# Applying the weight to A x, holding both operands as hi and lo, and a new order of the epilogues in a two-layer graph kernel

## The chip, the cores and the metric

The kernel runs on one core of a Trainium2 chip. The metric is the device time in microseconds, the median of several runs. Times inside an execution are counted from the start of the span of one profiled execution. The engines are TensorE (PE), VectorE (DVE), ScalarE (ACT), GpSimd (POOL) and SyncE (SP), which only issues DMAs here.

## What is computed

A is an 8192 x 8192 matrix of fp32, x is 8192 x 128. Layer 0 is a graph product with a residual and a normalisation, layer 1 uses the result X:

```python
xw    = x @ weight                               # 8192x128 @ 128x128
Vxw   = adj @ xw
scale = sum(d_list * filt * d_list, axis=0)      # one number per row
out   = adj @ (scale[:, None] * Vxw) + bias
x     = layernorm(x + out)                       # X
msg   = adj.T @ x
inv   = where(isinf(1 / H.sum(axis=0)), 0, 1 / H.sum(axis=0))   # H = adj
x     = layernorm(x + msg * inv[:, None])
```

## The kernel before

The kernel keeps the 128 features on the partitions of PSUM and streams A. A *unit* is 128 rows by 1024 columns of A (or of its transpose AT), 512 KB in fp32; a *block* is 8 units (1024 x 1024); a *chunk* is 1024 nodes, so there are 8 chunks. To keep fp32 precision with the faster fp32r matmuls each unit is split: ACT writes `hi` (L376, L380), its rounded copy; DVE writes `lo = raw - hi` (L456); PE adds three products per operand, hi with w_hi, hi with w_lo, lo with w_hi, each as two matmuls of 128x512 (L567): 6 matmuls a unit. The 128 x 128 weights of each unit, `w_hi` (ACT, L362) and `w_lo` (DVE, L444), are split again for every half block, whatever the stage. A unit that serves two operands at once (a *dual* unit) has 12 matmuls.

Stage 1 makes A(xw) chunk by chunk from AT: 64 blocks, of which 28 are dual, since AT(J, I) for J < I serves both A(xw) and A s, where s = scale * A(xw) of the chunks that are already done. Ten blocks of stage 2 (operand s alone) are woven into the last chunk of stage 1; the other 26 follow, in chunks of 3, 2, 6, 5, 4, 3, 2 and 1 blocks. Stage 3 multiplies A by X: 64 blocks, 8 chunks of 8. In all there are 164 blocks or 1312 units, 9216 matmuls of 128x512.

During chunk 0 of stage 1, x is loaded in 8 pieces (L277), each transposed by PE (L614, 8 instructions) and multiplied by the weight (L624, 16 records), with ACT copying each result (L417, L421). Both operands live in `features`.

After each chunk comes an epilogue, hung on quarters of the next blocks: ACT copies the sum out of PSUM (L390, L393, L395), PE turns it (L602), DVE adds or scales (L491 to L511); in stages 2 and 3 DVE takes statistics (`bn_stats`, L521), POOL works out the factors (L319 to L334: ten small operations, the first one L319) and ACT normalises in two halves (L401). In program order ACT's first half comes 6 units after DVE's last statistics (stage 3: unit 25 after the end of the chunk against unit 19), while ACT itself may run up to 8 units ahead of PE. In stage 1 the epilogue turns two sums (main and side, 16 transposes), and before each chunk but the first two matmuls of zeros (L591) clear the side sum.

Buffers: `raw` has 8 slots (stage 3 takes 8 more, in `partial`); a load waits until DVE has made lo from the unit before it in its slot (L292). `hi` has 8 slots, `lo` 4. A slot of hi and lo is free when PE is done with its unit. Repeated stretches are loops (`Fori`), one body of stage 3 holding two chunks.

Of the kernel before, what the change touches and what calls it, by code (L numbers as in the profile page):

```python
# [7 lines left out]

# [7 lines left out]
BF16 = mybir.dt.bfloat16  # L26
# [5 lines left out]
P = 128  # L32
CHUNK = 1024
BANK = 512
HALVES = CHUNK // BANK
TILES = CHUNK // P
UNIT_TILES = 1
UNITS = TILES // UNIT_TILES
UNIT = UNIT_TILES * CHUNK
HALF = UNITS // 2  # L40
QUARTER = UNITS // 4
LO_RING = UNITS // 2
EPS = 1e-5
LARGEST_WITHOUT_INVERSE = 2.0 ** -128


def build(nc, x, A, AT, d, filt, weight, bias, out):
# [4 lines left out]
    assert NC % 2 == 0 and NC >= 8  # L52


    A_units = A.rearrange("(j u k p) i -> j u p k i", u=UNITS, k=UNIT_TILES, p=P)
    AT_units = AT.rearrange("(j u k p) i -> j u p k i", u=UNITS, k=UNIT_TILES, p=P)
# [3 lines left out]
    def first_block3(I):  # L60

        return NC * NC + NC * (NC + 1) // 2 + NC * I

    with ExitStack() as ctx:
        def sb(name, shape, dt=F32):
            return ctx.enter_context(nc.sbuf_tensor(name, shape, dt))
# [3 lines left out]


        features = sb("features", [P, 2, N])

        partial = sb("partial", [P, N])
        raw = sb("raw", [P, UNITS, UNIT])

        assert N >= UNITS * UNIT
        slots = [raw[:, :, :], partial[:, 0:UNITS * UNIT].rearrange("p (u n) -> p u n", u=UNITS)]
        hi = sb("hi", [P, UNITS, UNIT], F32R)
        lo = sb("lo", [P, LO_RING, UNIT], F32R)  # L80

        HB = TILES // 2 * P
        w_hi = sb("w_hi", [P, 2, 2, HB], F32R)
        w_lo = sb("w_lo", [P, 2, 2, HB], F32R)
        turn = sb("turn", [P, CHUNK])
        rows = sb("rows", [P, TILES, P])
# [12 lines left out]
        zeros = sb("zeros", [P, BANK], BF16)  # L99
        stats = sb("stats", [P, TILES, 6])  # L100
# [3 lines left out]
        rstd = sb("rstd", [P, TILES])  # L104
        half_rstd = sb("half_rstd", [P, TILES])
        minus_half = sb("minus_half", [P, TILES])
        shift = sb("shift", [P, TILES])


        main = [ctx.enter_context(nc.psum_tensor(f"main{p}", [P, HALVES, BANK], F32)) for p in range(2)]  # L110
        side = [ctx.enter_context(nc.psum_tensor(f"side{p}", [P, HALVES, BANK], F32)) for p in range(2)]

        main.append(side[0])

        x_loaded = [sem(f"x_loaded{c}") for c in range(NC)]
        small_loaded = sem("small_loaded")
        w_loaded = sem("w_loaded")
        consts_ready = sem("consts_ready")
        CONSTS = 6
        x_turned = sem("x_turned")  # L120
        x_turn_ready = sem("x_turn_ready")
        xw_summed = sem("xw_summed")
        xw_ready = sem("xw_ready")
        side_zeroed = sem("side_zeroed")
        scale_step = sem("scale_step")
        raw_loaded = [[sem(f"raw_loaded{s}_{u}") for u in range(UNITS)] for s in range(2)]
# [7 lines left out]
        released = sem("released")  # L134
        stored = sem("stored")
        rows_free = sem("rows_free")
        residual_added = sem("residual_added")
# [3 lines left out]
        scaled = sem("scaled")  # L141
        normed = sem("normed")
        deg_step = sem("deg_step")

        block = ctx.enter_context(nc.Block())


        x_turned_bank = side[1][:, :, :].rearrange("p h n -> p (h n)")
        xw_bank = main[1][:, :, :].rearrange("p h n -> p (h n)")

        XW_AHEAD = 2

        def walk(eng, work, epilogue, xw=None):

            def chunk1(I):


                par, B = I % 2, NC * I

                def single(J, B, hooks={}):
                    work(1, I, J, B, par, False, hooks)  # L170

                def dual(J, B):
                    work(1, I, J, B, par, True, {})


                lead = 3 if I == 1 else 1
                for k in range(lead):
                    single(I + k, B + k, epilogue(1, I - 1, I - 1, 1 - par, B)[0] if k == 0 else {})
                pairs = min(NC - I - lead, I)
                with eng.Fori(0, pairs) as k:  # L180
                    dual(k, B + lead + 2 * k)
                    single(I + lead + k, B + lead + 1 + 2 * k)
                if I + lead + pairs < NC:
                    with eng.Fori(I + lead + pairs, NC) as J:
                        single(J, B - I + pairs + J)
                if pairs < I:
                    with eng.Fori(pairs, I) as J:
                        dual(J, B + NC - I + J)

            def last_chunk1():  # L190


                B = NC * (NC - 1)
                work(1, NC - 1, NC - 1, B, 1, False, epilogue(1, NC - 2, NC - 2, 0, B)[0])
                work(1, NC - 1, 0, B + 1, 1, True, {})
                work(1, NC - 1, 1, B + 2, 1, True, {})

                def three(k):
                    work(1, NC - 1, 2 + k, B + 3 + 3 * k, 1, True, {})
                    work(2, 0, k, B + 4 + 3 * k, 0, False, {})  # L200
                    work(2, 1, 1 + k, B + 5 + 3 * k, 2, False, {})

                three(0)
                with eng.Fori(1, NC - 3) as k:
                    three(k)
                return B + 3 * (NC - 2)

            for J in range(NC):
                work(1, 0, J, J, 0, False, xw(J) if xw else {})
            for I in range(1, NC - 1):  # L210
                chunk1(I)
            B = last_chunk1()

            kind, chunk, left = 1, NC - 1, 1
            late = {}
            for I in range(NC):
                acc = 2 if I == 1 else I % 2
                hooks = epilogue(kind, chunk, NC + I - 1, left, B)
                first_J = I + (NC - 3 if I < 2 else 0)
                peeled = min(NC - first_J, 3)  # L220
                left_over = {u: hook for group in hooks[peeled:3] for u, hook in group.items()}
                for k in range(peeled):
                    work(2, I, first_J + k, B + k, acc, False, {**late, **hooks[k]})
                    late = {}
                if first_J + peeled < NC:
                    with eng.Fori(first_J + peeled, NC) as J:
                        work(2, I, J, B - first_J + J, acc, False, {})
                B += NC - first_J
                kind, chunk, left, late = 2, I, acc, left_over

            def chunk3(I, par, kind, late={}):
                B = first_block3(I)
                hooks = epilogue(kind, I - 1 if kind == 3 else NC - 1, 2 * NC + I - 1, 1 - par, B)

                def pair(k, even_hooks, odd_hooks):

                    n, F = NC // 2 * I + k, first_block3(0)
                    even, odd = (0, F + n + 1, 2), (1, n - 1, 2)
                    if isinstance(n, int) and n < 2:
                        even = (0, F + 2 * n, 1)  # L240
                        odd = (0, F + 1, 1) if n == 0 else (1, 0, 0)
# [427 lines left out]
```

## Time and profile before

| | |
|---|---|
| median of 3 runs | 2302.13 us (2299.97 to 2302.27) |
| span of the profiled execution | 2298.1 us |
| PE, busy share of the span | 95% |
| DVE | 80% |
| ACT | 70% |
| POOL | 8% |
| mean granted TensorE clock | 0.978 |
| bytes moved by DMA, mean rate | 697.99 MB, 304 GB/s |

The profiled execution's own time is not given apart from its span; the median of the runs lies 4.0 us above that span. A busy share says little here, since matmuls overlap in the records: what counts is how far apart they start. The stretches of the span differ in what ends their waits, so they are read one by one.

### The profile page before, as it was taken

What the parts mean: (1) busy time and instruction counts of PE and PEld (TensorE: products, weight loads), DVE (VectorE), ACT (ScalarE), POOL (GpSimd) and SP (SyncE); (2) the same over time, 40 slices, a digit from 0 to 9 for tenths busy, and PEclk for the clock granted to TensorE, in tenths of its full rate; (3) what the DMA queues carried; (4) which work ended last, traced back from release to release, by engine and by line L of the source; (5) the groups of instructions that cost most, each with busy time, mean ns of one, the idle gap of its engine ahead of it and who ended that gap; (6) DMA issues with size and microseconds to landing.
All of it is one profiled execution on the core that took longest, in us unless ns stands there. A gap on an engine that the chain in (4) does not pass through costs nothing.

```text
span 2298.1 us, 34465 instructions
## 1 busy us (share of the span) xinstructions
PE 2193.1 (95%) x9678; PEld 1801.4 (78%) x9678; DVE 1834.1 (80%) x1819; ACT 1617.9 (70%) x2329; POOL 173.6 (8%) x178
## 2 busy tenths in 40 slices
PE   8999999999999999999998999879999999999996
PEld 7888888888888888888886877658787777778775
DVE  6888696877666656687797988779898898989986
ACT  7888685766555545575686887767787687777875
POOL 0000000000000000000003112220202102021020
PEclk9999999999999999999998999899999999999998
DMA  9999797877776767688897998889998999999993
GB/s 342 341 343 340 257 352 244 295 269 264 232 256 202 252 192 221 215 306 279 277 375 259 384 342 320 283 302 391 331 390 320 373 360 327 372 337 379 362 327 134
DMA packets 199102, 697.99 MB, mean 304 GB/s; under 512 B 21441, under 2 KB 30017, under 8 KB 198977
## 3 DMA queue, kind: packets, MB, share of 16 engines
q1 hardware_dynamic: 197392, 692.21, 84.9%
q0 software_dynamic: 1152, 4.19, 0.5%
q8 instruction: 44, 0.72, 0.1%
q14 instruction: 82, 0.66, 0.1%
q10 hardware_dynamic: 432, 0.20, 0.0%
HBM read 692.32 MB, written 4.19 MB: 303 GB/s over the span
## 4 chain that ended last, share of the span: by engine, by line
issue 89%; POOL 7%; DMA 2%; ACT 1%; POOLq 0%; ACTq 0%
POOL var L319 5%; DMA out<-rows 2%; POOL half_rstd L329 1%; ACT rows L401 1%; ACT hi L380 0%; POOL mean L331 0%; POOL var L326 0%; POOL spread L323 0%; POOL var L324 0%; POOL spread L321 0%; POOL mean L320 0%; POOL rstd L332 0%; POOL shift L334 0%; ACT features L401 0%; ACTq L370 0%
## 5 line engine op out<-in xcount | busy, mean ns | idle before, releaser
L456 DVE TENSOR_TENSOR lo<-raw,hi 128x1024 fp32r<-128x1024 f32 x1064 | 1261.4, 1222 | 339.6 <-PE side L567 263.1
L567 PE MATMUL main<-hi,w_hi 128*128 128x512 f32 x2512 | 796.2, 399 | 71.0 <-ACT hi L380 63.0
L567 PE MATMUL main<-lo,w_hi 128*128 128x512 f32 x2512 | 786.8, 395 | 0.0
L567 PE MATMUL main<-hi,w_lo 128*128 128x512 f32 x2512 | 786.1, 395 | 0.0
L567 PEld LDWEIGHTS main<-hi,w_hi 128*128 128x128 f32 x2512 | 474.7, 191 | 180.1 <-ACT hi L380 73.0
L362 ACT ACTIVATE w_hi<-features 128x512 fp32r<-128x512 f32 (+3 forms) x328 | 230.5, 703 | 501.8 <-PE side L567 336.4
L567 PEld LDWEIGHTS main<-lo,w_hi 128*128 128x128 f32 x2512 | 477.0, 191 | 106.6 <-DVE lo L456 7.1
L380 ACT ACTIVATE hi<-raw 128x1024 fp32r<-128x1024 f32 x552 | 548.8, 1046 | 16.6 <-DMA raw<-AT 8.9
L567 PEld LDWEIGHTS main<-hi,w_lo 128*128 128x128 f32 x2512 | 479.6, 191 | 101.8
L376 ACT ACTIVATE hi<-raw 128x1024 fp32r<-128x1024 f32 x512 | 533.7, 1047 | 0.9 <-DMA raw<-AT 0.7
L456 DVE TENSOR_TENSOR lo<-partial,hi 128x1024 fp32r<-128x1024 f32 x248 | 288.7, 1222 | 45.7 <-ACT hi L380 44.9
L444 DVE TENSOR_TENSOR w_lo<-features,w_hi 128x512 fp32r<-128x512 f32 (+1 forms) x328 | 255.1, 778 | 49.3 <-ACT w_hi L362 38.5
L319 POOL TENSOR_TENSOR var<-stats 128x8 f32<-128x8 f32 x16 | 114.2, 7140 | 2067.7 <-DVE stats L521 2067.7
L380 ACT ACTIVATE hi<-partial 128x1024 fp32r<-128x1024 f32 x248 | 245.4, 1044 | 0.0
L567 PE MATMUL side<-hi,w_hi 128*128 128x512 f32 x560 | 172.7, 390 | 0.0
L567 PE MATMUL side<-hi,w_lo 128*128 128x512 f32 x560 | 172.6, 390 | 0.0
L567 PE MATMUL side<-lo,w_hi 128*128 128x512 f32 x560 | 172.5, 390 | 0.0
L567 PEld LDWEIGHTS side<-hi,w_lo 128*128 128x128 f32 x560 | 105.1, 188 | 21.8
L567 PEld LDWEIGHTS side<-lo,w_hi 128*128 128x128 f32 x560 | 105.1, 188 | 21.8
L567 PEld LDWEIGHTS side<-hi,w_hi 128*128 128x128 f32 x560 | 105.1, 188 | 21.8
L376 ACT ACTIVATION_READ_ACCUMULATOR hi<-raw (+1 forms) x512 | 95.2, 186 | 0.0
L401 ACT ACTIVATE features<-rows,shift,rstd 128x128 f32<-128x128 f32 x64 | 26.2, 480 | 68.6 <-POOL shift L334 68.6
(58 smaller groups left out, 342.1 us busy)
## 6 DMA issues: line engine op xcount, KB each, us to landing
raw<-AT SPq DMA_DIRECT2D x800, 512.0 KB, 4.9
raw<-A SPq DMA_DIRECT2D x264, 512.0 KB, 5.5
partial<-A SPq DMA_DIRECT2D x248, 512.0 KB, 5.5
partial<-x SPq DMA_DIRECT2D x8, 512.0 KB, 7.0
out<-rows POOLq DMA_DIRECT2D x8, 512.0 KB, 5.6
d_sb<-d ACTq DMA_DIRECT2D x1, 96.0 KB, 2.4
filt_sb<-filt ACTq DMA_DIRECT2D x1, 96.0 KB, 4.5
w_sb<-weight SPq DMA_DIRECT2D x1, 64.0 KB, 2.2
```

The costliest lines, as they stand in the source:

```text
L319: pool.tensor_tensor(var4[:, :], even[:, :, 2], odd[:, :, 2], ALU.add)
L329: pool.tensor_tensor(half_rstd[:, :], var4[:, :], minus_half[:, :], ALU.pow).then_inc(factor_step, 1)
L362: act.activation(w_hi[:, half, ops, :], features[:, ops, bass.ds(J * CHUNK + half * HB, HB)], ACT.Copy).then_inc(w_hi_ready, 1)
L376: done = act.activation(hi[:, u, part], slots[which][:, u, part], ACT.Copy, accum_out=deg_parts[:, I, at])
L380: act.activation(hi[:, u, :], slots[which][:, u, :], ACT.Copy).then_inc(hi_ready, 1)
L401: done = act.activation(to, rows[:, t, :], ACT.Identity, bias=shift[:, t:t + 1], scale=rstd[:, t:t + 1])
L444: dve.tensor_tensor(w_lo[:, half, ops, :], features[:, ops, bass.ds(J * CHUNK + half * HB, HB)], w_hi[:, half, ops, :].bitcast(F32), ALU.s ...
L456: dve.tensor_tensor(lo[:, u % LO_RING, :], slots[which][:, u, :], hi[:, u, :].bitcast(F32), ALU.subtract).then_inc(lo_ready, 1)
L567: done = pe.matmul(into[n][:, b, :], weights[2 * w + op][k], tile[:, k * CHUNK + b * BANK:k * CHUNK + (b + 1) * BANK], start=start and k = ...
```

## The change

- The weight is applied after the product: A x is summed, copied out by ACT, and PE multiplies it by the weight in place of turning it (`turn_rows`, 8 matmuls of 128x128 for a chunk in stage 1). The 64 transposes of x and the 64 products with the weight ahead of stage 1 go, and so do their copies. x stays in `x_sb`, and is loaded again into `kept` in stage 2 (8 loads of 512 KB from ACT's queue) as the residual.
- The side sum is kept unturned, by one ACT copy with the bias, and added ahead of stage 2's turning; its 8 transposes a chunk go, and so do the zeros (the first matmul into it starts the sum).
- s and X are split once per chunk into `op_hi` and `op_lo`, and PE reads its weights from there in stages 2 and 3. Only x is still split for each half block, in stage 1.
- lo is written in place over raw. The ring has 10 slots in stage 1 and 18 after it (the room of x), and a slot is free when PE is done with its unit. hi has 4 slots in stage 1 and 6 after it.
- Everything is unrolled in Python: no `Fori`, and every wait is on a constant. SP's first load is a unit of AT, then x's first piece; the weight is loaded from ACT's queue.
- The steps of the epilogues are put at pairs of units after the end of the chunk, further apart. In stages 2 and 3 the statistics come in two parts, and ACT's normalisation comes 10 units after the last of them in program order. The stats, the factors and the PSUM accumulators have more buffers (two, two and four). In stage 3 scaling and residual are one operation for each tile, and the result is stored in two halves.

```diff
-                act.activation(w_hi[:, half, ops, :],
-                               features[:, ops, bass.ds(J * CHUNK + half * HB, HB)], ACT.Copy).then_inc(w_hi_ready, 1)
+                act.activation(w_hi[:, part], x_sb[:, J * CHUNK + half * BANK:J * CHUNK + (half + 1) * BANK],
+                               ACT.Copy).then_inc(w_hi_ready, 1)
...
+        raw = nc.alloc_sbuf_tensor_at("raw", [P, NEAR + FAR, CHUNK], F32, offset=begin)
+        lo = nc.alloc_sbuf_tensor_at("lo", [P, NEAR + FAR, CHUNK], F32R, offset=begin)
...
+            def wait_for_slot(n):
+                if slot_before[n] is not None:
+                    sp.wait_ge(unit_done, slot_before[n] + 1)
+                elif slot_of[n] >= NEAR:
+                    sp.wait_ge(w_lo_ready, 2 * x_split_of_chunk[slot_of[n] - NEAR] + 2)
...
+        if e.kind == 1:
+            at("act", e.after + 1, "copy_out", m)
+            at("pe", e.after, "turn", m)
+            at("dve", e.after + 3, "scale_rows", m)
+            at("act", e.after + 4, "split_hi", m)
+            at("dve", e.after + 5, "split_lo", m)
+        elif e.kind == 2:
+            at("act" if e.chunk == 0 else "dve", e.after + 2, "add_up", m)
+            at("pe", e.after + 2, "turn", m)
+            at("act", e.after + 4, "reload", m)
+            at("dve", e.after + 7, "add_rows", m)
+            at("dve", e.after + 9, "statistics", (m, 0))
+            at("dve", e.after + 10, "statistics", (m, 1))
+            at("act", e.after + 15, "normalize", (m, 0))
+            at("act", e.after + 17, "normalize", (m, 1))
+            at("act", e.after + 18, "split_hi", m)
+            at("dve", e.after + 20, "split_lo", m)
+        else:
...
+            at("act", e.after + 2, "copy_out", m)
+            at("pe", e.after + 1, "turn", m)
+            at("dve", e.after + 4, "add_rows", (m, 0))
+            at("dve", e.after + 5, "add_rows", (m, 1))
+            at("dve", e.after + 7, "statistics", (m, 0))
+            at("dve", e.after + 8, "statistics", (m, 1))
+            at("act", e.after + 13, "normalize", (m, 0))
+            at("act", e.after + 15, "normalize", (m, 1))
...
+            def turn_rows(m):
+                e = ends[m]
+                pe.wait_ge(turn_ready, m + 1)
...
+                for t in range(TILES):
+                    columns = turn[:, t * P:(t + 1) * P]
+                    if e.kind == 1:
+                        done = pe.matmul(rows_of(e.acc)[:, t, :], columns, w_sb[:, :], start=True, stop=True,
+                                         skip_group_check=True)
+                    else:
+                        done = pe.transpose(rows_of(e.acc)[:, t, :], columns, ident[:, :])
```

Here `e.after` counts pairs of units; `at(engine, pair, step)` puts a step behind that pair in the engine's program.

## Rows read from the trace of the kernel before

**Rows 1.** Windows by stage: us, busy by engine (instructions), clock, DMA share, GB/s.
```profile
16.50:122.50 106.00, 105.73 (x544) 89.39 (x544) 90.12 (x83) 92.59 (x166) 0.00 (x0) 1.00 1.00 349
122.50:1161.00 1038.50, 1038.50 (x4639) 860.17 (x4639) 755.63 (x675) 661.19 (x1117) 0.00 (x0) 1.00 0.80 267
1161.00:1497.00 336.00, 307.91 (x1323) 249.63 (x1321) 287.34 (x324) 259.27 (x316) 67.40 (x61) 0.95 0.89 326
1497.00:2279.00 782.00, 732.45 (x3136) 594.75 (x3136) 694.09 (x724) 595.02 (x716) 100.52 (x97) 0.97 0.92 343
```

**Rows 2.** Timeline of PE in stage 3: start, duration, instruction; 18 pairs from first to last.
```profile
2059.65 0.62 PE L567 MATMUL main<-hi,w_hi 128*128 128x512 f32 x2
...
2067.36 0.62 PE L567 MATMUL main<-lo,w_hi 128*128 128x512 f32 x2
```

**Rows 3.** Waits by engine: waited-for, us in total, times, longest.
```profile
ACT features L401 <- POOL shift L334: 68.6, 8, 9.3
ACT rows L401 <- POOL shift L334: 68.5, 8, 9.4
DVE w_lo L444 <- issue: 9.4, 2, 4.8
```

**Rows 4.** Timeline of all engines, first epilogue of stage 3; last POOL chain.
```profile
1632.52 7.99 POOL L319 TENSOR_TENSOR var<-stats 128x8 f32<-128x8 f32 x1 [97.87 <-DVE stats L521]
1632.95 4.63 DVE L456 TENSOR_TENSOR lo<-raw,hi 128x1024 fp32r<-128x1024 f32 x4
1637.49 0.68 DVE L444 TENSOR_TENSOR w_lo<-features,w_hi 128x512 fp32r<-128x512 f32 x1
1638.10 2.35 DVE L456 TENSOR_TENSOR lo<-partial,hi 128x1024 fp32r<-128x1024 f32 x2
1644.14 1.65 ACT L401 ACTIVATE rows<-rows,shift,rstd 128x128 f32<-128x128 f32 x4 [8.06 <-POOL shift L334]
1646.79 1.22 PE L567 MATMUL main<-hi,w_hi 128*128 128x512 f32 x2 [4.17 <-ACT hi L380]
1647.80 1.06 PE L567 MATMUL main<-hi,w_lo 128*128 128x512 f32 x2
...
2285.34 0.20 POOL L319 TENSOR_TENSOR var<-stats 128x8 f32<-128x8 f32 x1 [57.34 <-DVE stats L521]
```

**Rows 5.** Groups by line: count, busy us, mean ns of one, idle before.
```profile
L319 POOL TENSOR_TENSOR var<-stats 128x8 f32<-128x8 f32 x16 | 114.2, 7140 | 2067.7 <-DVE stats L521 2067.7
...
L521 DVE BATCH_NORM_STATS2 stats<-rows 128x6 f32<-128x128 f32 x128 | 27.6, 283 | 0.1
```

**Rows 6.** Timeline of PE at the products with the weight in chunk 0.
```profile
71.80 1.95 PE L624 MATMUL main<-w_sb,turn 128*128 128x128 f32 x16
73.50 0.71 PE L567 MATMUL main<-hi,w_hi 128*128 128x512 f32 x2
```

**Rows 7.** Timeline of PE at the start, at chunk 1 and its epilogue.
```profile
16.52 0.73 PE L567 MATMUL main<-hi,w_hi 128*128 128x512 f32 x2 [1.79 <-DVE w_lo L444]
...
122.54 0.61 PE L591 MATMUL side<-zeros 128*128 128x512 bf16 x2
...
123.44 0.63 PE L567 MATMUL main<-hi,w_lo 128*128 128x512 f32 x2
...
128.46 1.03 PE L602 MATMUL side<-ident,rows 128*128 128x128 f32 x8
...
130.12 0.71 PE L567 MATMUL main<-hi,w_hi 128*128 128x512 f32 x2
```

**Rows 8.** DMA issues of the page: count, KB each, median us to landing.
```profile
raw<-AT SPq DMA_DIRECT2D x800, 512.0 KB, 4.9
```

**Rows 9.** Windows of 10 and 20 us: the last two columns are DMA share and GB/s.
```profile
50.00:60.00 10.00, 10.00 (x59) 8.65 (x57) 8.90 (x9) 7.82 (x16) 0.00 (x0) 1.00 0.99 309
...
2060.00:2080.00 20.00, 20.00 (x90) 16.58 (x89) 20.00 (x21) 15.95 (x19) 0.00 (x0) 1.00 1.03 410
```

**Rows 10.** Timeline of ACT: four splits in a row.
```profile
1151.02 3.89 ACT L380 ACTIVATE hi<-raw 128x1024 fp32r<-128x1024 f32 x4
```

More of the change, by code:

```diff
@@ L19 @@
+from collections import namedtuple
 from contextlib import ExitStack
@@ L57, in build, with at @@
+    x_split_of_chunk = {blocks[b].J: x_turn[b] for b in x_blocks}
+    A_pairs = A.rearrange("(j k p) i -> j p k i", k=UNITS, p=P)
+    AT_pairs = AT.rearrange("(j k p) i -> j p k i", k=UNITS, p=P)
     x_chunks = x.rearrange("(c t p) f -> c p t f", t=TILES, p=P)
     out_chunks = out.rearrange("(c t p) f -> c p t f", t=TILES, p=P)
-    def first_block3(I):
-        return NC * NC + NC * (NC + 1) // 2 + NC * I
+    steps = {}
+    def at(engine, pair, what, which):
+        steps.setdefault((engine, pair), []).append((what, which))
@@ L581, in work @@
-            def work(phase, I, J, B, acc, dual, hooks, slot=None):
-                first = isinstance(J, int) and J == (0 if phase == 3 else I)
-                if first:
-                    n = NC * (phase - 1) + (0 if phase == 2 and I == 1 else I)
-                    if not is_first(n):
-                        pe.wait_ge(released, n)
-                    if phase == 1 and not (isinstance(I, int) and I == 0):
-                        for b in range(HALVES):
-                            pe.matmul(side[acc][:, b, :], zeros[:, 0:P], zeros[:, :], start=True, stop=False,
-                                      skip_group_check=True)
-                multiply(phase, J, B, acc, dual, hooks, first)
@@ new lines, in multiply, with operands @@
+            def multiply(into, weights, tile, start):
+                for h in range(HALVES):
+                    done = pe.matmul(psum[into][:, h, :], weights, tile[:, h * BANK:(h + 1) * BANK],
+                                     start=start, stop=False, skip_group_check=True)
+                return done
+            def operands(b, u):
+                kind, I, J, acc, side, first = blocks[b]
+                at = slice(J * CHUNK + u * P, J * CHUNK + (u + 1) * P)
+                own = (acc, w_hi[:, u * P:(u + 1) * P], w_lo[:, u * P:(u + 1) * P])
+                held = (side if kind == "xs" else acc, op_hi[:, at], op_lo[:, at])
+                return (own, held) if kind == "xs" else (own,) if kind == "x" else (held,)
@@ L643 @@
+            for pair in range(last_step):
+                if pair < n_pairs:
+                    b, u = pair // PAIRS, 2 * (pair % PAIRS)
+                    work(b, (u,))
+                    work(b, (u + 1,))
+                for what, which in steps_at("pe", pair):
+                    turn_rows(which)
 def kernel(x, adj, L0_gnn_d_list, L0_gnn_weight, L0_gnn_filt, L0_gnn_bias):
```

710 lines of the change are left out of this document (340 added, 370 removed).

## The prediction

> **What bounds the kernel now.** I read the views from coarse to fine. The windows by stage show what each stretch costs and whether PE is full [rows 1]: chunk 0 of stage 1 and its end take from the start to 122.5 us, the rest of stage 1 with ten blocks of stage 2 1038.5 us with PE busy throughout, the other 26 blocks of stage 2 336 us, stage 3 782 us, and a tail of 19.1 us is left to the end of the span (2298.1). The last two stages have PE idle for 28 and 50 us, and a lower clock besides.
>
> The timeline of PE gives the pace: 17 pairs of matmuls from 2059.65 to 2067.36, so 0.2268 us a matmul and 1.361 us a unit of six [rows 2]. At that pace 9216 matmuls are 2090 us of the 2298. With 0.83 us for eight transposes (half of the 1.66 us between 128.46 and 130.12 [rows 7]), stage 2's 208 units and 8 epilogues make 283.1 + 6.6 = 290 us, and stage 3's 512 units and its 7 inner epilogues 696.8 + 5.8 = 703 us. So 46 us are lost in stage 2 and 79 in stage 3; little is lost in stage 1.
>
> The waits name the place: ACT's normalisation waits for POOL 16 times, up to 9.4 us, 137 us in all [rows 3]. The timeline of one epilogue shows why POOL is late [rows 4]. Its first operation starts at 1632.52. With DVE empty, at 2285.34, the same operation takes 0.20 us; here it lasts 7.99 us and ends at 1640.51, just when DVE's unbroken train of lo and w_lo (4.63, then 0.68 and 2.35 us) runs out. The 16 of them are busy for 114.2 us [rows 5]: 15 last 5.1 or 8.0 us, each to the end of such a train. So POOL doesn't get in while DVE goes on without a gap, DVE goes on until ACT stops feeding it, and ACT stops because it waits for POOL. The rest of POOL's chain is 3.6 us (1640.51 to 1644.14). Then come ACT's 1.65 us and a new hi; PE has been idle 4.17 us, and its pairs are 0.85 to 1.0 us apart where they were 0.45: the granted clock falls to the lower of its levels, 1.2 GHz, for some 3 us, and costs half of that.
>
> The Trainium skill ("SBUF — State Buffer", "Who interferes with whom") says that a DVE instruction with two SBUF inputs and a GpSimd instruction that reads SBUF exclude each other for one instruction, by issue order. By it POOL would enter behind one lo, within 1.2 us; the row shows it held behind seven DVE instructions, so the row decides. By the page's rule the stall term below would be 4 us in place of 18.
>
> **Chunk 0 and the start.** Out go the 64 transposes of x and the products with the weight, 1.70 us for each piece's products [rows 6] and 0.83 for its transposes, seven pieces after the start: 17.7 us of PE. The first piece stands ahead of everything: PE starts at 16.52 [rows 7]. In the changed kernel it needs x's first piece (some 7.5 us, for a unit of AT is issued before it), one w_hi and one w_lo: about 9. PE alone would be done at 9 + 64 x 1.361 = 96 us. But DMA then ends last: 64 units and 8 pieces of x must land. At 410 GB/s [rows 9] a unit takes 524,288 / 410,000 = 1.28 us. A piece of x lies in 512-byte rows and costs more: the window from 50 to 60 us moved 3.09 MB with one piece in it and full queues [rows 9]; less the piece, 2.57 MB at 410 is 6.3 us, which leaves 3.7 for it at most. The queues' share there is 0.99 against 1.03 in the full window, so 9.6 us of the ten are at that rate, and I take 3.3. So 2 to the first byte (an estimate, below the 4.9 to landing [rows 8]), 82, 26, and 2.3 for the last hi and lo: 112 us, a gain of 10.5. Bounds: 96 (PE's own end, if x is cheap) and 116 (3.7 a piece).
>
> **The rest of stage 1.** PE is full before [rows 1], so only PE's own work counts. The zeros go: 122.54 to 123.44 is 0.90 where a pair takes 0.454, so 0.45 in each of seven chunks, 3.1 us. Sixteen transposes (1.66) become sixteen records of the product with the weight (1.70): nothing. PE now turns after two units, not four: ACT makes the unit's hi behind the last product (1.05), then copies (1.0), 2.1 against 2.7 us, so no wait. DVE needs 1.14 us a lo (4.63 for four, less one's 1.22, over three) and 0.61 for w_lo (1637.49 to 1638.10 [rows 4]) each four units: 1.29 against 1.361. ACT needs 0.95 for a hi (3.89 for four, likewise [rows 10]), 0.1 for its sum and 0.14 of w_hi: 1.2. Four slots of hi leave ACT 4.1 us to PE's next need against 1.05 to 1.7. A slot of raw is now held until PE is done; from there to its next hi are 10 - 4 = 6 units, 8.2 us, against a landing of 4.9 [rows 8]. Nothing is late, and the stage keeps 1035.4.
>
> **Stages 2 and 3.** The split of the weights goes, 0.61 of DVE in four units: 1.14 a unit, 0.22 below PE's pace, where it was 0.07 below. An epilogue adds, in stage 3, eight tile operations (not shown before; 0.2 us each like bn_stats, 27.6 / 128 [rows 5], and 0.3 as the other end, that operation's own 283 ns) and eight bn_stats: 3.3 us of DVE in four steps. Between them it regains 0.22 a unit, so its arrears after the last statistics (unit 17) are 1.4 us, and gone six units later. ACT needs the factors only after unit 27. POOL therefore gets its gap, at the latest when DVE has made lo 27, at 22 x 1.361 + 2.25 = 32.2 us after the chunk's end; with 3.8 of POOL, 1.65 and 1.05 of ACT hi 28 is there at 38.7, and PE wants it at 28 x 1.361 + 0.8 = 38.9. At worst some tenths are lost: I take 0.5 a chunk, 4 us. DMA runs at 524,288 / 1.361 = 385 GB/s and 6 for the stores, under 410.
>
> In stage 2 the steps are 5.1 us of DVE an epilogue (three of 1.14 and 1.6 of statistics), 41 in all: 208 x 1.14 + 41 = 278 against 290 of PE. But chunks of 3, 2 and 1 blocks put epilogues over each other. From unit 199 to 229 DVE gets 11.7 us on top and regains 6.7: arrears of 5.0, where six slots of hi leave 5.4. It has no gap then, so POOL is held until ACT stops: arrears 2.6 + 3.8 + 1.65 + 1.05 = 9.1 against 5.9 to PE's need, 3 us a time. Three such at the end (9, some 8 of it falling into stage 3), two short ones at the beginning (4), and 2 for the other three: stage 2 becomes 290 + 6 = 296, stage 3 703 + 8 + 4 = 715. The bounds of these 18 us of stalls are 0 and, were each as dear as today's 7.8 (125 over 16), 125. DMA has to move 208 units and 8 reloads of x in stage 2, 266 + 26 = 292 us: just under 296. What goes besides are gaps of up to 4.8 us at the jump back of a loop [rows 3]; they are in the 79.
>
> **Tail.** One DVE operation of 1.2 us is gone and half of the store is out early: 19.1 becomes 17.6.
>
> **Sum.** 112 + 1035.4 + 296 + 715 + 17.6 = 2176 us of span, 122 less; the median of before lies 4.0 above its span, so 2180.
>
> **The rivals.**
> *Another 38 us of holes* (0.12). POOL's chain has six links by semaphores, and each may need a gap of its own; short gaps between two lo are not seen to let it in. For it: the 15 trains. Against it: ACT's ten units of distance. At 3.5 us in each of 16 epilogues, 56 for 18: 2218.
> *DMA has the last word for long* (0.08). Before, the mean of stage 3 is 343 GB/s and that of chunk 0 349 [rows 1]; the 410 stood for 20 us [rows 9]. If 360 is all that lasts, a unit takes 1.456: 49 us more in stage 3, 208 x 1.456 + 26 = 329 in place of 296 in stage 2, 11 in chunk 0, less the 18 of stalls that it hides: 75, 2255. The Trainium skill ("DMA: Bandwidth & Descriptors", "Specifications") has about 358 GB/s as a core's limit at HBM, which speaks against this change; the 410 of a full window [rows 9] is above it. By it the sum would be about 2255.
> *Code loading* (0.05). Unrolled, no engine runs a loaded body again. A gap of 3 to 4.8 us stood at jumps [rows 3]; some 20 of 3 us uncovered make 2240. Against: chunk 0 was straight code before, with PE full.
> *Slower than before* (0.04): raw is released by PE, not by DVE. If loads land late, the pace of single units in stage 1 is landing / 6. It decides above 8.2 us; at 10.5 us each of the 368 single units costs 1.75, 0.39 more: 143 us, 2323. Against: 4.9 now, and 7.7 with six loads in a full queue (6 x 1.28).
> *The change does nothing* (0.03): PE stays as it is because something not seen holds it, for example turns that wait for ACT; 2300.
>
> **How the numbers follow.** The forecast's own case has 0.68 and reaches from 2148 (chunk 0 at PE's pace, no stalls) to 2205. The range goes on through the first rival and up to the third: 2148 to 2240. Faster by over 0.2% (about what a measurement of this kernel can tell from no change) is all but the last two: 0.93; within it 0.03; slower 0.04.
>
> **What would show it.** PE's pairs still 0.4535 us apart; PE starting at 9 and chunk 1 at some 112 with full queues; waits of ACT for POOL below 3 us outside the short chunks; POOL's first operation still long where DVE has no gap; windows of stage 3 near 390 GB/s; no wait of ACT for raw after chunk 0. It would be wrong if ACT often waited for loads, if PE waited at its turns, or if the clock fell in stage 3.

## The result, and the profile after

The changed kernel takes 2176.68 us (median of 4 runs, 2175.81 to 2178.3) against 2301.8 beside it: 0.9461 of the time before, 95% interval 0.9448 to 0.9475. The prediction was 2180. The profiled execution has a span of 2175.1 us.

The windows by stage, cut where PE passes from one stage to the next (columns as in [rows 1]):

```profile
8.18:106.40 98.22, 95.28 (x384) 72.02 (x385) 87.47 (x85) 82.03 (x147) 0.00 (x0) 1.00 1.04 394
106.40:1142.00 1035.60, 1035.60 (x4626) 859.53 (x4625) 714.64 (x657) 668.71 (x1107) 0.00 (x0) 1.00 0.80 273
1142.00:1448.90 306.90, 297.50 (x1321) 242.65 (x1320) 267.40 (x273) 236.98 (x258) 75.82 (x55) 0.99 0.99 369
1448.90:2156.90 708.00, 706.69 (x3137) 582.35 (x3136) 638.30 (x651) 562.65 (x598) 131.52 (x110) 1.00 0.98 375
```

PE's idle time in stage 3 was 50 us and is 1.3; the clock there was 0.97 and is 1.00. The cuts follow from the turns: 109.13 less two units of 1.361 for the end of chunk 0, 1144.71 likewise for the start of stage 2, 1457.11 less six units for that of stage 3. Against the terms of the sum:

| | before | forecast | after |
|---|---|---|---|
| start and chunk 0 | 122.5 | 112 | 106.4 |
| rest of stage 1 | 1038.5 | 1035.4 | 1035.6 |
| stage 2, 26 blocks | 336 | 296 | 306.9 |
| stage 3 | 782 | 715 | 708.0 |
| tail | 19.1 | 17.6 | 18.2 |

PE's pace is what it was, as its timeline in stage 3 shows (17 pairs in 7.71 us, as in [rows 2]):

```profile
1899.65 0.62 PE L556 MATMUL side<-hi,op_lo 128*128 128x512 f32 x2
...
1907.36 0.61 PE L556 MATMUL side<-hi,op_hi 128*128 128x512 f32 x2
```

The waits by engine answer to [rows 3]; L365 is now ACT's normalisation, L399 and L394 its hi, L316 the last of POOL's operations, and L502 DVE's split of x's weights (8.2 of its 10.6 us are PE's start):

```profile
ACT kept L365 <- POOL shift L316: 62.7, 15, 9.2
ACT hi L394 <- DMA raw<-AT: 13.8, 18, 2.1
PE main L556 <- DVE hi L502: 10.6, 8, 8.2
PE main L556 <- ACT hi L399: 7.1, 3, 4.5
DVE kept L469 <- DMA kept<-x: 2.8, 2, 1.7
```

ACT's 137 us of waiting for POOL are 62.7, of which 9.2 are the tail. PE waited 14 times for hi before, 63.0 us in all; now the main sum waits three times (once 4.5 us) and the side sum once (0.6). Of ACT's fourteen waits for POOL before the tail only four reach PE: what counts is which wait outlasts PE's supply. One epilogue of stage 3 in the timelines of POOL, DVE and ACT, beside [rows 4]:

```profile
1650.21 5.58 POOL L300 TENSOR_TENSOR var<-stats 128x8 f32<-128x8 f32 x1 [65.23 <-DVE stats L488]
1655.76 1.29 POOL L301 TENSOR_TENSOR mean<-stats 128x8 f32<-128x8 f32 x1
...
1658.75 1.05 POOL L307 TENSOR_TENSOR var<-var,spread 128x8 f32<-128x8 f32 x1
1659.87 2.71 POOL L309 TENSOR_TENSOR half_rstd<-var,minus_half 128x8 f32<-128x8 f32 x1
...
1663.09 0.20 POOL L316 TENSOR_TENSOR shift<-zero_col,mean 128x8 f32<-128x8 f32 x1
...
1649.97 12.45 DVE L510 TENSOR_TENSOR lo<-raw,hi 128x1024 fp32r<-128x1024 f32 x10
...
1663.33 1.65 ACT L365 ACTIVATE kept<-kept,shift,rstd 128x128 f32<-128x128 f32 x4 [2.17 <-POOL shift L316]
```

Here the first operation ends at 1655.79, five or six lo behind the last statistics, while DVE goes on to make ten: POOL gets in as soon as DVE has caught up with ACT. Behind it the chain is torn: three single operations last 1.05 to 1.29 us in place of 0.20, and the power 2.71 in place of 1.66, each waiting for a lo to end. From the last statistics to the factors 13 us pass.

The largest hole that is left lies in stage 2, behind its second chunk, where two epilogues overlap (the next one, 2.28 us up to 1423.02, lies behind its fifth). Timelines of POOL, DVE, ACT and PE:

```profile
1230.78 12.40 POOL L300 TENSOR_TENSOR var<-stats 128x8 f32<-128x8 f32 x1 [11.30 <-DVE stats L488]
...
1236.21 6.90 DVE L510 TENSOR_TENSOR lo<-raw,hi 128x1024 fp32r<-128x1024 f32 x6
...
1246.81 1.65 ACT L365 ACTIVATE kept<-kept,shift,rstd 128x128 f32<-128x128 f32 x4 [7.98 <-POOL shift L316]
...
1249.55 1.19 PE L556 MATMUL main<-hi,op_hi 128*128 128x512 f32 x2 [4.51 <-ACT hi L399]
1250.54 1.05 PE L556 MATMUL main<-hi,op_lo 128*128 128x512 f32 x2
```

It is the picture of before, and the lower clock with it: pairs of 0.85 us to about 1255.

The epilogue before it shows which of DVE's operations hold POOL up:

```profile
1204.35 0.21 POOL L300 TENSOR_TENSOR var<-stats 128x8 f32<-128x8 f32 x1 [1202.66 <-DVE stats L488]
...
1205.23 11.48 POOL L305 TENSOR_SCALAR var<-var 128x8 f32<-128x8 f32 x1
...
1204.11 1.21 DVE L463 TENSOR_TENSOR turn<-side,kept 128x1024 f32<-128x1024 f32 x1
1205.23 11.43 DVE L510 TENSOR_TENSOR lo<-raw,hi 128x1024 fp32r<-128x1024 f32 x10
```

DVE goes on without a gap from 1204.11 to 1216.66. Beside its sum L463, which has one input in PSUM and one in SBUF, POOL's first four operations take 0.20 to 0.21 us each; the fifth begins with the ten lo, whose inputs both lie in SBUF, and ends with them. At 1414.28 and 1444.01 L463 lets POOL's operations pass in the same way. So it is not a busy DVE that keeps POOL out, but a train of operations with both inputs in SBUF.

### The profile page after: what moved, and what is told of

The parts are those of the page before. It is cut to its first block, busy times and chain, and to the rows that moved or that the text cites. A ratio compares the mean times of both kernels' runs of the same rounds, so it can differ in the third digit from the quotient of the medians.

```text
span 2175.1 us, 26035 instructions
## 1 busy us (share of the span) xinstructions
PE 2136.2 (98%) x9472; PEld 1757.4 (81%) x9472; DVE 1712.3 (79%) x1681; ACT 1557.6 (72%) x2121; POOL 213.2 (10%) x185
## 4 chain that ended last, share of the span: by engine, by line
PE 85%; DVE 5%; POOL 4%; DMA 2%; ACT 2%; issue 1%; SPq 0%; ACTq 0%; DVEq 0%; POOLq 0%
PE main L556 49%; PE side L556 35%; DVE lo L510 3%; DMA raw<-AT 2%; POOL var L300 2%; POOL var L305 1%; ACT hi L399 1%; PE main L602 1%; ACT kept L365 1%; DMA kept<-x 1%; POOL half_rstd L309 1%; DVE stats L488 0%; POOL var L307 0%; SPq L276 0%; DVE op_lo L495 0%
## 5 line engine op out<-in xcount | busy, mean ns | idle before, releaser
L510 DVE TENSOR_TENSOR lo<-raw,hi 128x1024 fp32r<-128x1024 f32 x1312 | 1551.6, 1221 | 314.1 <-ACT hi L394 176.0
L399 ACT ACTIVATE hi<-raw 128x1024 fp32r<-128x1024 f32 x800 | 826.9, 1057 | 203.9 <-PE side L556 116.5
L394 ACT ACTIVATE hi<-raw 128x1024 fp32r<-128x1024 f32 x512 | 541.7, 1058 | 333.1 <-PE side L556 292.4
L556 PE MATMUL main<-hi 128*128 128x512 f32 x2048 | 551.3, 391 | 10.6 <-DVE hi L502 10.6
L556 PEld LDWEIGHTS main<-hi 128*128 128x128 f32 x2048 | 384.4, 188 | 93.2 <-DVE hi L502 13.5
L556 PE MATMUL side<-hi,op_hi 128*128 128x512 f32 x1216 | 375.3, 390 | 0.6 <-ACT hi L399 0.6
L556 PE MATMUL side<-lo,op_hi 128*128 128x512 f32 x1216 | 375.0, 390 | 0.8 <-DVE lo L510 0.8
L556 PE MATMUL side<-hi,op_lo 128*128 128x512 f32 x1216 | 374.4, 389 | 0.0
L556 PE MATMUL main<-lo,hi 128*128 128x512 f32 x1024 | 317.8, 392 | 0.6 <-DVE lo L510 0.6
L556 PE MATMUL main<-hi,op_hi 128*128 128x512 f32 x832 | 258.7, 392 | 7.2 <-ACT hi L399 7.1
L556 PE MATMUL main<-lo,op_hi 128*128 128x512 f32 x832 | 258.4, 392 | 1.2 <-DVE lo L510 1.2
L502 DVE TENSOR_TENSOR hi<-x_sb,hi 128x512 fp32r<-128x512 f32 x128 | 88.5, 691 | 125.4 <-ACT hi L384 125.3
L365 ACT ACTIVATE kept<-kept,shift,rstd 128x128 f32<-128x128 f32 x128 | 52.5, 482 | 62.7 <-POOL shift L316 62.7
## 6 DMA issues: line engine op xcount, KB each, us to landing
x_sb<-x SPq DMA_DIRECT2D x8, 512.0 KB, 11.5
```

Of the source, the lines that this page charges most:

```text
L365: done = act.activation(tile_rows(kept, e.chunk)[:, t, :], tile_rows(kept, e.chunk)[:, t, :], ACT.Identity, bias=shift[:, k % 2, t:t + 1], ...
L394: act.activation(hi[:, hi_of[n], :], raw[:, slot_of[n], :], ACT.Copy, accum_out=deg_parts[:, blocks[b].I, at:at + 1]).then_inc(hi_ready, 1)
L399: act.activation(hi[:, hi_of[n], :], raw[:, slot_of[n], :], ACT.Copy).then_inc(hi_ready, 1)
L502: dve.tensor_tensor(w_lo[:, part], x_sb[:, J * CHUNK + half * BANK:J * CHUNK + (half + 1) * BANK], w_hi[:, part].bitcast(F32), ALU.subtrac ...
L510: dve.tensor_tensor(lo[:, slot_of[n], :], raw[:, slot_of[n], :], hi[:, hi_of[n], :].bitcast(F32), ALU.subtract).then_inc(lo_ready, 1)
L556: done = pe.matmul(psum[into][:, h, :], weights, tile[:, h * BANK:(h + 1) * BANK], start=start, stop=False, skip_group_check=True)
```

## The experiments

Times are medians, and ratios are to runs of the kernel before on the same chip, whose medians lie between 2300.16 and 2301.8 us; differences from the changed kernel are differences of medians from different series.

**1. Later in the kernel before (b_late).** One part of the change alone: ACT's normalisation in stage 3 as far behind the statistics as in the changed kernel.

```diff
-                q = (1, 3) if kind == 2 and chunk == NC - 2 else (0, 1)
+                q = (1, 3) if kind == 2 and chunk == NC - 2 else (2, 3) if kind == 3 else (0, 1)
```

> The kernel before, with ACT's normalisation in stage 3 put 4 units later (behind units 29 and 31 after the end of a chunk in place of 25 and 27, so 10 units behind DVE's last statistics, as in the changed kernel). Theory 'arrears': what closed the holes is that DVE has time to catch up, not the distance. DVE regains only 0.07 us a unit here, so its train goes on until ACT stops, wherever that is: the waits of ACT for POOL in stage 3 stay at 7 to 9 us each (59 us in seven), time 2302 within 8 us. Rival 'distance': four units more, 5.4 us, are taken off each wait; seven or eight holes of stage 3 shrink by most of their 9 us: 2245 to 2260.

Measured: 2298.59 us, 0.9993 of before (0.9983 to 1.0002). The same waits in its profile:

```profile
ACT rows L401 <- POOL shift L334: 65.4, 8, 9.3
```

They were 68.5 [rows 3]. The same epilogue as in [rows 4], in POOL's timeline:

```profile
1632.12 13.14 POOL L319 TENSOR_TENSOR var<-stats 128x8 f32<-128x8 f32 x1 [96.34 <-DVE stats L521]
```

POOL's first operation lasts 13.14 us in place of 7.99, in all seven inner epilogues of stage 3: the train is four lo and a w_lo longer. Moving the waiting step back does nothing where DVE's train moves back with it; 'distance' alone falls.

**2. The small operations on DVE, in the kernel before (b_dve).** The suspected cause alone is taken away. `norm_factors` is called by DVE behind its last statistics. The run leaves out the power -1/2, for which a product stands.

```diff
-                last_half = lambda: statistics(range(TILES // 2, TILES))
+                last_half = lambda: (statistics(range(TILES // 2, TILES)), norm_factors(m - NC))
...
-                pool.tensor_tensor(half_rstd[:, :], var4[:, :], minus_half[:, :], ALU.pow).then_inc(factor_step, 1)
+                dve.tensor_scalar(half_rstd[:, :], var4[:, :], -0.5, None, ALU.mult).then_inc(factor_step, 1)
```

> The kernel before, with the ten small operations of the factors on DVE right behind the last statistics, in place of POOL (as in the changed kernel's run of that kind, the power -1/2 is a product with -0.5, so the values are not those of the reference). Theory 'lock': the 16 waits of ACT for POOL (137 us) and the 14 holes of PE of 4 to 5 us with the low clock behind them go; DVE, at 1.29 us a unit and 6.4 us an epilogue, is then about even with PE: stage 2 and 3 lose 30 to 50 us in place of 125, 2210 to 2235. Rival: DVE was the bound and more work on it makes it slower: 2300 to 2340.

Measured: 2201.7 us, 0.9567 (0.9552 to 0.9581), better than either expected. Windows of its stages 2 and 3, and its waits:

```profile
1161.00:1460.00 299.00, 295.68 (x1325) 242.61 (x1323) 295.54 (x386) 260.78 (x316) 0.00 (x0) 0.99 0.97 365
1460.00:2180.00 720.00, 707.44 (x3119) 579.15 (x3120) 705.46 (x812) 596.63 (x715) 6.33 (x7) 1.00 0.97 374
...
PE main L564 <- DVE w_lo L417: 13.9, 14, 1.9
...
ACT rows L374 <- DVE shift L455: 6.9, 1, 6.9
...
ACT features L374 <- DVE shift L455: 5.0, 2, 2.6
```

ACT waits for the factors once in the tail (6.9 us) and twice in stage 2 (5.0). Though DVE has more work than in the kernel before (it is busy for 98 to 99% of both stages), 99.6 us are gained without a new order, a held split, another ring or unrolled code. The gain lies in stages 2 and 3, which take 299 + 720 us in place of 336 + 782: 99 us, where the whole change brings 103 in these two. So the lock between the two engines was the loss, not DVE's load as such. One thing is not separated: the ten operations take 1.5 us on DVE (1580.70 to 1582.21) against 3.6 on POOL, in part because the power of 1.64 us is left out. But without the lock 3.6 us would fit into the six units (8.2 us) that ACT has.

**3. The same on the changed kernel (a_dve).** The same edit of `norm_factors`, called behind the second half of the statistics.

```diff
                     elif what == "statistics":
                         statistics(*which)
+                        if which[1]:
+                            norm_factors(which[0] - NC)
```

> The changed kernel, with the ten small operations of the factors on DVE, right behind the last statistics, in place of POOL; DVE has no power here, so the power -1/2 is a product with -0.5 and the values are not those of the reference. POOL only stores. Some 2.3 us more of DVE in each epilogue. Theory 'lock' (POOL is kept out by DVE's train, and that is what is left of the holes): the waits of ACT for the factors fall from 62.7 us to below 15, the holes of 4.5 us go; stage 2 is then DVE's to within a few us (278 + 18 = 296): 2160 to 2172. Rival: the holes are ACT's and DVE's load as such, and more DVE work makes them larger: 2180 to 2195.

Measured: 2161.44 us, 0.9394 (0.9379 to 0.941), 15 below the changed kernel. Its waits:

```profile
ACT kept L338 <- DVE shift L484: 6.5, 1, 6.5
PE main L553 <- DVE lo L505: 4.4, 5, 1.6
```

By the turns of PE, cut as above, stage 2 takes 292.9 us in place of 306.9 and stage 3 709.2 in place of 708.0. What was left of the holes in stage 2 was the lock too; stage 3 gains nothing by it. The power is left out here as well.

**4. DVE's relief given back (a_wlo).** In stages 2 and 3 DVE does one more operation for each half block, as long as the split of weights that the change removed.

```diff
+                elif u % HALF == 0:
+                    dve.wait_ge(spare_set, 2 * (b - wide_skip(b)) + u // HALF + 1)
+                    dve.tensor_tensor(spare[:, :], spare_in[:, :], spare_in[:, :], ALU.add).then_inc(spare_set, 1)
```

> The changed kernel, with one DVE operation more for each half block of stages 2 and 3 (128x512, two SBUF inputs, as the split of the weights was: 0.61 us, 0.15 a unit), into a tile that nobody reads. Theory 'arrears': DVE regains only 0.07 us a unit; in stage 3 it is 2.5 us behind when ACT stops, which makes a hole of 2 to 4 us a chunk, and stage 2 is DVE's own (208 x 1.29 + 41 = 309 us against 290): 2220 to 2245, with the waits of ACT for POOL above 100 us. Rival 'distance': DVE's extra work is beside PE's, 2177 to 2185.

Measured: 2247.09 us, 0.977 (0.9753 to 0.9786): 70 us more, above the 43 to 68 expected. Its waits:

```profile
ACT kept L371 <- POOL shift L322: 122.2, 16, 10.4
PE main L567 <- ACT hi L405: 25.4, 8, 5.5
PE side L567 <- ACT hi L405: 23.6, 6, 5.2
```

The added work is 2 x 100 half blocks of 0.61 us, 122 us, all of it beside PE's; PE waits 14 times for hi, 49 us in all. In the seven inner epilogues of stage 3 POOL's first operation lasts 13.1 us in place of 5.6: it doesn't get in before ACT stops and DVE has no hi left. So holding s and X split is worth much more than PE sees of the operations themselves: it gives DVE the slack by which POOL gets in.

**5. The distance on the changed kernel (a_near, a_far, a_far8).** ACT's normalisations and the split of X are put 4 units earlier (a_near), and later by 4 (a_far) and 8 (a_far8). The numbers behind `e.after` count pairs of units. The diff is that of a_near in stage 3; in a_far the two lines have 15 and 17, in a_far8 17 and 19. Stage 2 has 15 and 17 in the changed kernel and is moved by as much, its split of X with it (in a_near ACT's part of the split alone).

```diff
-            at("act", e.after + 13, "normalize", (m, 0))
-            at("act", e.after + 15, "normalize", (m, 1))
+            at("act", e.after + 11, "normalize", (m, 0))
+            at("act", e.after + 13, "normalize", (m, 1))
```

> The changed kernel, with ACT's normalisations (and the split of X behind them) 4 units earlier, 6 units behind the last statistics, as in the kernel before. Theory 'arrears': DVE's arrears after the last statistics are 1.9 us with the 0.27 us that a tile operation takes in the trace, and it regains 0.22 a unit, so POOL still gets in by unit 23 or soon behind; in stage 3 at most 0.5 us a chunk more, in the short chunks of stage 2 about 1 us each: 2180 to 2190. Rival 'distance': the holes come back, up to 7.8 us in each of 16 epilogues: 2240 to 2280.

> The changed kernel, with ACT's normalisations (and the split of X) 4 units later, 14 behind the last statistics. The run with them 4 units earlier cost 26 us. Theory 'chain between gaps': POOL's chain takes some 13 us from the last statistics, since it gets in only between lo, and 10 units (13.6) just cover it; so 4 more give little: the waits of ACT for POOL in stage 3 (26 us) fall to near 10, 2170 to 2177. Rival 'every unit counts the same': 26 us for 4 units, 2150 to 2158.

> The changed kernel, with ACT's normalisations (and the split of X) 8 units later, 18 behind the last statistics. With 4 units later the waits of ACT for POOL inside stage 3 fell from 26.5 to 7.9 us and in stage 2 from 27.0 to 7.8, and the time by 6. Theory 'chain between gaps': little is left to gain; 2163 to 2172. Rival: steps of the short chunks come to lie on those of the first chunks of stage 3 and cost it: above 2176.

Measured: 2203.26 us (0.9578, 0.9562 to 0.9594), 2170.22 (0.9436, 0.9423 to 0.9449) and 2168.66 (0.942, 0.9407 to 0.9433). The waits of a_near, and of a_far:

```profile
ACT kept L365 <- POOL shift L316: 99.1, 16, 10.1
PE main L556 <- ACT hi L399: 21.3, 9, 5.3
```

```profile
ACT kept L365 <- POOL shift L316: 24.9, 5, 9.2
PE main L556 <- ACT hi L399: 3.0, 2, 2.6
```

Four units earlier cost 27 us, four later give 6, the next four nothing that can be told (1.6 us, intervals overlap). A steady epilogue of a_near in stage 3, in POOL's timeline:

```profile
1669.64 5.59 POOL L300 TENSOR_TENSOR var<-stats 128x8 f32<-128x8 f32 x1 [70.66 <-DVE stats L488]
...
1679.63 0.20 POOL L316 TENSOR_TENSOR shift<-zero_col,mean 128x8 f32<-128x8 f32 x1
```

The first gap comes as in the changed kernel, and behind it the chain takes 4.6 us and not 7.5, because ACT now stands and DVE with it. PE waits 0.5 us in such an epilogue, and a chunk takes 89.0 us in place of 87.9: seven of them are 8 of the 27 us. The rest lies where epilogues overlap: stage 2 takes 317.1 us in place of 306.9, and the beginning of stage 3 has holes of 4.13 and 2.67 us. So my 'arrears' theory missed a_near mostly in the short chunks, where it had allowed 1 us each; 'distance' missed it by 37 us and more. In a_far the gain lies in stage 2 (294.7 us), and stage 3 keeps 709.0. Slack lets POOL in, and distance covers the torn chain: for its 13 us ten units (13.6 us) are just enough in steady work, six (8.2) are not. The two are not worth the same: in stages 2 and 3 the changed kernel gains 103 us, and with the old six units it still gains 77, while distance alone, in stage 3, brought nothing (1).

**6. A forced gap (a_gap).** In stage 2 DVE stands still behind the last statistics until POOL is done.

```diff
                     elif what == "statistics":
                         statistics(*which)
+                        if which[1] and ends[which[0]].kind == 2:
+                            dve.wait_ge(norm_ready, which[0] - NC + 1)
```

> The changed kernel; in stage 2 DVE waits, right behind the last statistics of a chunk, until POOL has the factors. Theory 'lock': POOL's chain takes 3.8 us when DVE is still, DVE falls back by as much, which its lead bears mostly, and ACT's waits for POOL in stage 2 (27 us in five) go, with the hole of 4.5 us and its low clock: 2165 to 2173. Rival: in the short chunks DVE's lead is spent, so its 3.8 us come through to PE in each: 2180 to 2195.

Measured: 2180.94 us (2177.42 to 2184.41; 0.9484, 0.9471 to 0.9497): no gain, 4 us more at the medians, with intervals that just touch. Its waits:

```profile
ACT kept L365 <- POOL shift L316: 29.3, 8, 9.2
PE main L558 <- DVE lo L510: 8.7, 6, 4.1
PE main L607 <- DVE turn L463: 3.3, 1, 3.3
```

ACT's waits are halved and no PE wait for hi is left, but waits for lo (before 1.7 us) and for the turn's source stand in their place, and DVE stands 32 us for POOL. By the turns, stage 2 takes 301.4 us in place of 306.9 and stage 3, into which its last epilogues reach, 713.4 in place of 708.0. The price moved from ACT to DVE, whose lead in the short chunks was spent.

**7. x in runs of 4 KB (a_rows, a_rows2, a_rows2_far).** Node p*8+t of a chunk goes to partition p, tile t; AT, x and out are rearranged in the same way as A below. In a_rows PE's turns read every eighth column; in a_rows2 the copies that write the turns' source do so; the third adds the distance of a_far. In the diff, the line of `columns` is a_rows' own, and that of the copy belongs to the other two; `by_tile` and `strided` view the two sides so that the turn's source comes out tile by tile.

```diff
-    A_pairs = A.rearrange("(j k p) i -> j p k i", k=UNITS, p=P)
+    A_pairs = A.rearrange("(j p k) i -> j p k i", k=UNITS, p=P)
...
-                    columns = turn[:, t * P:(t + 1) * P]
+                    columns = turn[:, :].rearrange("f (p t) -> f t p", t=TILES)[:, t, :]
...
-                act.activation(turn[:, :], flat(e.acc), ACT.Copy).then_inc(turn_ready, 1)
+                act.activation(by_tile(turn[:, :]), strided(flat(e.acc)), ACT.Copy).then_inc(turn_ready, 1)
```

> The changed kernel, with a chunk's node p*8+t on partition p and tile t in place of t*128+p: x, its second loading and the result move as one run of 4 KB for each partition in place of eight of 512 bytes; a unit of A or AT is every eighth row, each still one run of 4 KB; PE's turns read every eighth column of their source. Theory 'chunk 0 is DMA's': a piece of x costs (106.4 - 2 - 82 - 2.3) / 8 = 2.5 us of the queues now and 1.3 then, so chunk 0 ends at 97 to 98, where PE's own pace ends it; in stage 2 the second loading takes 10 us less of the queues and DVE's wait for it (2.8 us) goes: 2162 to 2170. Rival: PE is held in chunk 0 by the short hi ring and not by DMA, or rows eight apart are read more slowly: 2175 to 2190.

> The changed kernel with a chunk's node p*8+t on partition p and tile t (x, its second loading and the result in runs of 4 KB), as in a_rows, but PE's turns read their source in order, and the copies that write it (ACT's and DVE's) read PSUM, and DVE's also kept, at every eighth column. In a_rows a turn's 16 products took 3.99 us in place of 1.95. Theory 'the strided weights cost it': 8 turns of 2.0 us are 16 us, so 2185 - 16 = 2169, 2166 to 2173; if the strided copies are slower, ACT's and DVE's show it by their durations. Rival: reading A by every eighth row is what costs: 2180 to 2190.

> Both: the rows of 4 KB with turns in order, and the normalisations 4 units later. If the two gains (6 us each) are independent, chunk 0 and the epilogues: 2160 to 2168. Rival: the later normalisation already took what the rows give in stage 2: 2166 to 2172.

Measured: 2185.22 us (0.95, 0.9487 to 0.9513), 2171.96 (0.9436, 0.9424 to 0.9449) and 2162.62 (0.9398, 0.9385 to 0.941). The windows of 20 us are of chunk 0. The changed kernel:

```profile
60.00:80.00 20.00, 19.66 (x82) 14.92 (x82) 17.89 (x18) 16.05 (x30) 0.00 (x0) 1.00 1.05 390
```

a_rows, with its first turn:

```profile
60.00:80.00 20.00, 19.91 (x86) 15.61 (x84) 18.32 (x19) 17.28 (x31) 0.00 (x0) 1.00 1.03 409
...
105.59 3.99 PE L602 MATMUL main<-w_sb,turn 128*128 128x128 f32 x16
```

a_rows2, with its first turn and DVE's strided sum:

```profile
105.70 1.95 PE L608 MATMUL main<-w_sb,turn 128*128 128x128 f32 x16
...
L469 DVE TENSOR_TENSOR turn<-side,kept 128x1024 f32<-128x1024 f32 x4 | 8.4, 2109 | 0.0
```

With runs of 4 KB the queues give a flat 409 GB/s through chunk 0, and its turn comes 3.5 us sooner (105.6 against 109.13), where I had expected 8 to 9: chunk 0 was DMA's, as forecast, and still is. A block with its piece of x now takes 11.5 us of the queues (SP issues two pieces at 62.14 and 73.63), and PE's eight units take 10.9. a_rows as a whole missed its 2162 to 2170 the other way: the turns ate the gain up, since weights read at every eighth column make the turn's products 3.99 us in place of 1.95. With the stride moved into the copies, ACT's copy keeps its 1.01 us, but DVE's sum goes from 1.21 to 2.11. The two gains, 4.7 and 6.5 us, add up and a little more: 2162.62 is the lowest time of a kernel here that leaves nothing out, 14 us below the changed one.

**8. Eight slots of raw (a_raw8).**

```diff
-NEAR = 10
+NEAR = 8
```

> The changed kernel with 8 slots of raw in stage 1 (16 after it) in place of 10 (18). A load of stage 1 then has 8 - 4 = 4 units, 5.4 us, from the release of its slot to the time when its hi can begin, against a median of 5.1 to landing. Theory 'landing sets a pace of landing / 4' (the mechanism of the rival that was slower): single units of stage 1 go at about 1.4, some 300 of them, and chunk 0 with loads that land after 8 to 11 us slower: 2190 to 2240. Rival: ACT's waits for raw stay few, since the double units give the loads time: 2177 to 2182.

Measured: 2176.0 us (0.9457, 0.9444 to 0.947), the same as with ten. Its waits:

```profile
ACT hi L394 <- DMA raw<-AT: 18.4, 26, 2.5
```

They were 13.8, and all of them in chunk 0; now ACT also waits 17 times for raw in the rest of stage 1, 6.9 us in all. From turn to turn (109.55 to 1146.26 in place of 109.13 to 1144.71) the rest of stage 1 takes 1.1 us more. So the mechanism of the slower rival begins to show with two slots less, and is still far from its price.

## Why the prediction was right

- **What bounded the kernel.** Right, and now shown: the lock's removal alone brings 99.6 us (experiment 2), and it stays put when only the waiting step is moved (1).
- **The sum.** That 2180 lies within 4 us of 2176.68 is in part luck: against the forecast chunk 0 came out 5.6 us shorter, stage 2 10.9 longer, stage 3 7.0 shorter and the tail 0.6 longer, and the median lies 1.6 us above the span, where I had added 4.0.
- **Stages 2 and 3.** The mechanism was right, the two sizes were off and partly cancelled. The stalls came to 17 us in stage 2 (306.9 less 290), where I had 6 (my own terms, 1 + 4 + 2, add up to 7), and to 5 in stage 3 (708 less 703), where I had 12. In stage 2 the term "two short ones at the beginning (4)" was mis-sized: one of them is the hole of 4.5 us above with its low clock, where windows of 20 us from 1220 and 1240 have 84 and 57 matmuls and a full one has 90: 39 x 0.227, some 9 us. Another 5 us go in the windows from 1360 and 1420, with 85 and 72 matmuls. The working had left out that DVE waits for the second loading of x as well (1.67 us at 1218.33: issued at 1205.34, it landed 13 us later). In stage 3 the 5 us all lie before 1520, where the last epilogues of stage 2 end and I had 8; my 0.5 a chunk came to nothing, since from 1520 on PE is full in every window. The eight tile operations take 0.27 us each (2.16 for eight in the tail), between my 0.2 and 0.3, and POOL's first gap came five to six lo behind the statistics, where I had six.
- **Ten units of distance.** The step "3.8 of POOL" failed as a size, without harm to the sum: the chain takes 7.5 us behind its first gap, and ten units covered it with nothing to spare. That they did is luck in part. With six (5) I expected 3 to 13 us more and got 27.
- **Chunk 0.** Right that DMA ends last (7), and it ended at 106.4 in place of 112. PE began at 8.18, where I had 9. The queues were fuller than in [rows 1] (share 1.04 and 394 GB/s against 1.00 and 349), and two terms of my sum were off and partly cancelled. Two issues of pieces of x by SP, and the window from the start to the end of chunk 0:

```profile
64.03 0.44 SPq L261 DMA_DIRECT2D x_sb<-x  x1
...
76.11 0.44 SPq L261 DMA_DIRECT2D x_sb<-x  x1
...
0.00:106.40 106.40, 95.28 (x384) 72.02 (x385) 88.22 (x86) 85.09 (x151) 0.90 (x9) 1.00 1.03 383
```

Eight units and a piece take 12.08 us of full queues, so a piece costs 12.08 - 8 x 1.28 = 1.8 us, where one window of [rows 9] had let me take 3.3. That is 12 us less in all. On the other side, 383 GB/s over 106.4 us are 40.8 MB, some 77 loads of 512 KB where chunk 0 has 72: SP loads ahead into the ring. By an estimate from these rows the five others take 6 to 7 us of the queues, where my sum had 2.3 behind the last load.
- **Rest of stage 1.** Right: PE is full throughout, as before [rows 1], and 2.9 us are saved where 3.1 were forecast. ACT's waits for raw, 13.8 us in all, lie in chunk 0; behind it the stage has none, as expected.
- **Tail.** 18.2 against 17.6. The eight tile operations take 2.16 us in place of two DVE operations of 1.22 each, so only 0.3 us is gone where I counted 1.2, and POOL begins as much later. From ACT's copy to its normalisation 10.2 us pass, as before; from there to the end 8.0 in place of 8.9, by the halved store.
- **The rivals.** "Another 38 us of holes" did not come, but its mechanism did: several links of POOL's chain wait for a lo of their own, and only the ten units hide it. Experiment 4 shows how near the holes lie: 0.15 us a unit of DVE work is 70 us. "DMA has the last word" is refuted by the windows: stage 3 ran at 375 GB/s over 708 us with its last units already loaded, and 20 us windows at up to 412. The 358 GB/s that the Trainium skill ("DMA: Bandwidth & Descriptors", "Specifications") has for a core are below what the windows show here, with one core running. "Code loading": no gap like the 4.8 us of [rows 3] is left on DVE. POOL's first operation at 1230.78 lasted 12.40 us, behind ten lo and a split. The rule of the Trainium skill on exclusion for one instruction ("SBUF — State Buffer", "Who interferes with whom"), by which it would enter behind one lo, does not agree with that row; the single operations of 1.05 to 1.29 us, which wait for one lo each, do agree with it.

## What to carry to other kernels

When a small GpSimd operation takes microseconds, look at where it ends: if that is the end of an unbroken train of VectorE operations with two SBUF inputs, VectorE keeps it out, and any engine that waits for the small one and feeds VectorE closes the circle. Then either move the small operations to the engine that does the train (1.5 us of its time in each of 16 epilogues brought 100 here, with the power left out), or give that engine slack, and put the waiting step behind the whole torn chain. Slack comes first: distance without it brought nothing, and the new order at the old distance 77 of the 103 us that these stages gain. Price work on a side engine by what it lets in, not by its own duration: 122 us of hidden VectorE work cost 70.

## What I had not expected of the hardware

- Moving the ten operations to a VectorE that was busy for 89% of stage 3 (694 of 782 us) already made the kernel faster by 99.6 us (0.9567), more than my 66 to 91.
- A VectorE sum with one input in PSUM lets GpSimd's operations pass at 0.20 to 0.21 us each; behind the ten lo that follow it without a gap the next one lasts 11.48.
- When GpSimd gets in between two lo, some of its next operations still wait for a lo: single ones of 0.20 us then last 1.05 to 1.29, so a chain of ten takes 7.5 us behind its first gap against 3.6 to 3.8 on a still VectorE.
- TensorE weights in fp32 read at every eighth column doubled the turn's 16 records from 1.95 to 3.99 us (a weight load goes from 191 to 333 ns, in the transposes from 140 to 190); ScalarE's copy from PSUM at the same stride stayed at 1.01 us, VectorE's sum of PSUM and SBUF at that stride went from 1.21 to 2.11.
- With one load in nine made of 512-byte packets the queues give 390 GB/s where runs of 4 KB alone give 409, at no less busy a share (1.05 against 1.03); such a load costs 1.8 us of them against 1.28.
